# Reordered instruction lists around the state update and in the first item of a three-layer graph GRU

### Which function is being tuned?

```python
def _gru_cell(inp, h, w_ih, w_hh, b_ih, b_hh):
    gi = inp @ w_ih.T + b_ih
    gh = h @ w_hh.T + b_hh
    i_r, i_z, i_n = jnp.split(gi, 3, axis=-1)
    h_r, h_z, h_n = jnp.split(gh, 3, axis=-1)
    r = jax.nn.sigmoid(i_r + h_r)
    z = jax.nn.sigmoid(i_z + h_z)
    n = jnp.tanh(i_n + r * h_n)
    return (1.0 - z) * n + z * h

# x: (32, 512, 256) float32, adj: (32, 512, 512) int32, weight: (3, 256, 256)
h = jnp.maximum(_layernorm(x, axis=-1), 0.0)
A = (adj != 0).astype(x.dtype)
for i in range(3):
    m = jnp.einsum('bnd,de->bne', h, weight[i])
    aggr = jnp.einsum('bst,bsd->btd', A, m)
    h = _gru_cell(aggr, h, w_ih, w_hh, b_ih, b_hh)
return x + h
```

### Which lines change?

In items 5 and 0 `shared_sum` and `shared_sum_n` stand ahead of `renew` instead of behind it. GpSimd makes the low part of T1 before the low part of the state's sums (`th24_low`) in every item. The statistics of the next pair's layernorm come first in the lists of items 1 and 3 (before: late in items 0 and 3 in all pairs but the first, where they were in 1 and 3), their mean and variance after `shared_sum_n`; `ln_offset` goes from item 1 to item 2. In the first item VectorE's agg sums and low parts come before the biases, the last raw weight blocks before `shared_sum`, `ln_offset` behind both forms, GpSimd's `rstd` behind the low parts of T1 and T2, and ScalarE's last raw blocks before it copies m5; two z gates come before the state's high part.

```diff
--- before.py
+++ after.py
@@ -525,9 +525,10 @@
                                    ALU.add).then_inc(fin_summed, 1)
 
             def first_item():
+                ta_low(0, 0, T1)
                 th24_low(0, 0)
-                ta_low(0, 0, T1)
                 ta_low(0, 0, T2)
+                rstd(0, 1)
                 formh_low(2)
                 form_low(2)
                 ta_low(0, 0, T3)
@@ -540,8 +541,8 @@
 
             def item(p, q, first, last):
                 l, m = q // 2, q % 2
+                ta_low(p, q, T1)
                 th24_low(p, q)
-                ta_low(p, q, T1)
                 ta_low(p, q, T2)
                 if first and q % 2 == 0:
                     forms_low(l, 2)
@@ -558,7 +559,7 @@
                     fin_sum(p - 1, m)
                 if l == LAYERS - 1 and not last:
                     ln_lo(p + 1, m)
-                if q in (1 if first else 0, 3) and not last:
+                if q in (1, 3) and not last:
                     rstd(p + 1, q // 2)
                 if first and q % 2 == 1 and l + 1 < LAYERS:
                     forms_low(l + 1, 0)
@@ -578,7 +579,6 @@
             formh_low(1)
             th13_low(0, 0)
             form_low(1)
-            rstd(0, 1)
             first_item()
             pair(0, first=True)
             with pool.Fori(1, PAIRS - 1) as p:
@@ -687,12 +687,16 @@
                     act.wait_ge(form_ready, FORMS * (forms + 1))
                     act.activation(wx_hi[:, forms, 3:3 + FORMS, :, :], form_sb[:, :, :, :],
                                    ACT.Copy).then_inc(form_hi_ready, 1)
+                if weights:
+                    z_gate(c22_sb, 1, 1)
+                    z_gate(a_ps, 0, 0)
                 if not last:
                     act.wait_ge(u3_ready, items(p, q))
                     act.wait_ge(u3n_ready, items(p, q))
                     th13_high(*following(p, q))
-                z_gate(c22_sb, 1, 1)
-                z_gate(a_ps, 0, 0)
+                if not weights:
+                    z_gate(c22_sb, 1, 1)
+                    z_gate(a_ps, 0, 0)
                 act.wait_ge(pre_ready[0][0], items(p, q))
                 act.wait_ge(pre_ready[0][1], items(p, q))
                 tanh(0)
@@ -709,6 +713,8 @@
                 copy_m1n(0, 0)
                 formh_high(2)
                 form_high(2)
+                rawh_high_last()
+                raw_high_last(0)
                 copy_m5(0, 0)
                 copy_m5n(0, 0)
                 ta_high(0, 0, T3)
@@ -717,10 +723,9 @@
                 form_high(3)
                 ta_high(0, 0, T4)
                 ln_hi(0, 1)
-                rawh_high_last()
-                raw_high_last(0)
                 act.activation(prod_sb[:, 1, :, :], prod_sb[:, 1, :, :], ACT.Copy,
                                scale=wx_scale[:, 0:1]).then_inc(wx_scaled, 1)
+                act.wait_ge(biases_ready, 2)
                 act.wait_ge(rz11_ready, 1)
                 r_gate(a_ps, 0, 0)
                 gates_second(0, 0, False, weights=1)
@@ -836,7 +841,6 @@
             for n in range(10, WPRODS):
                 copy_product(n)
             form_high(1)
-            act.wait_ge(biases_ready, 2)
             first_item()
             pair(0, first=True)
             with act.Fori(1, PAIRS - 1) as p:
@@ -1025,12 +1029,6 @@
                 dve.tensor_tensor(c22n_sb[:, :, :], bn_ps[:, :, :], m5n_sb, ALU.add).then_inc(c22n_ready, 1)
 
             def first_item():
-                ta1_sum(0, 0)
-                low_agg(0, 0, 0)
-                ta2_sum(0, 0)
-                low_agg(0, 0, 1)
-                ta3_sum(0, 0)
-                ta4_sum(0, 0)
                 first_statistics(1)
                 first_mean(1)
                 for k in (2, 3):
@@ -1038,14 +1036,13 @@
                     if k == 2:
                         dve.wait_ge(prod_ready, WPRODS)
                     make_form(0, k)
-                    if k == 2:
-                        ln_offset(0, 1)
+                rawh_low_last()
+                raw_low_last(0)
+                ln_offset(0, 1)
                 shared_sum(0, 0)
                 shared_sum_n(0, 0)
                 dve.wait_ge(adj_loaded[1], 16)
                 make_mask(1)
-                rawh_low_last()
-                raw_low_last(0)
                 corner_sum(0, 0)
                 corner_sum_n(0, 0)
                 dve.wait_ge(formh_lo_ready, FORMS)
@@ -1069,9 +1066,13 @@
                 l, m = q // 2, q % 2
                 ended, coming = before(p, q), following(p, q)
                 early = first and q < ITEMS - 1
-                ahead = q in (1 if first else 0, 3) and not last
-                offset = q in (2 if first else 1, 4) and not last
+                ahead = q in (1, 3) and not last
+                offset = q in (2, 4) and not last
                 g = q // 2
+                if ahead:
+                    dve.wait_ge(x_loaded[g], loads(p + 1))
+                    ln_statistics(g)
+                    dve.wait_ge(ln_stats, SC * graphs(p + 1, g))
                 dve.wait_ge(ta_lo_ready[T1], items(*ended))
                 ta1_sum(p, q)
                 dve.wait_ge(n21_ready, items(*ended))
@@ -1086,17 +1087,27 @@
                 dve.wait_ge(ta_lo_ready[T3], items(*ended))
                 ta3_sum(p, q)
                 weigh(*ended, first)
-                renew(*ended, first)
-                shared_sum(p, q)
+                if q in (0, ITEMS - 1):
+                    shared_sum(p, q)
+                    shared_sum_n(p, q)
+                    renew(*ended, first)
+                else:
+                    renew(*ended, first)
+                    shared_sum(p, q)
                 if q < ITEMS - 1 or not last:
                     dve.wait_ge(th13_lo_ready, items(p, q))
                     th13_sum(*coming, early)
-                shared_sum_n(p, q)
+                if q not in (0, ITEMS - 1):
+                    shared_sum_n(p, q)
+                if ahead:
+                    ln_mean_var(g)
+                    dve.wait_ge(ln_aggr, SC * graphs(p + 1, g))
+                    ln_eps(g)
                 dve.wait_ge(n11_ready, items(p, q))
                 gate_n(p, q, 0, 0, an_ps)
                 pre_n(p, q, 0, 0, an_ps)
                 if offset:
-                    ln_offset(p + 1, (q - 1) // 3 if not first else (q - 2) // 2)
+                    ln_offset(p + 1, (q - 2) // 2)
                 corner_sum(p, q)
                 corner_sum_n(p, q)
                 if first and q % 2 == 1 and l + 1 < LAYERS:
@@ -1115,17 +1126,9 @@
                     dve.wait_ge(fin_summed, graphs(p - 1, q - 1))
                     add_half(q - 1, 0)
                 pre_n(p, q, 1, 1, c22n_sb)
-                if ahead:
-                    dve.wait_ge(x_loaded[g], loads(p + 1))
-                    ln_statistics(g)
-                    dve.wait_ge(ln_stats, SC * graphs(p + 1, g))
                 dve.wait_ge(n12_ready, items(p, q))
                 gate_n(p, q, 0, 1, pn_ps)
                 pre_n(p, q, 0, 1, pn_ps)
-                if ahead:
-                    ln_mean_var(g)
-                    dve.wait_ge(ln_aggr, SC * graphs(p + 1, g))
-                    ln_eps(g)
                 if l == LAYERS - 1 and not last:
                     dve.wait_ge(adj_loaded[m], loads(p + 1))
                     make_mask(m)
@@ -1254,14 +1257,20 @@
             dve.wait_ge(prod_ready, 2 * PER_LAYER)
             make_form(0, 1)
             rawh_low_top()
+            ta1_sum(0, 0)
+            low_agg(0, 0, 0)
             raw_low_top(0)
+            th13_sum(0, 0, True)
+            ta2_sum(0, 0)
+            low_agg(0, 0, 1)
+            th2_sum(0, 0, True)
+            th4_sum(0, 0, True)
+            ta4_sum(0, 0)
+            ta3_sum(0, 0)
             dve.wait_ge(b_loaded, 32)
             dve.tensor_tensor(bsum[:, :], bih_sb[:, :], bhh_sb[:, :], ALU.add).then_inc(biases_ready, 1)
             dve.tensor_scalar(bhn[:, :], bhh_sb[:, 2 * DC:3 * DC], gate_scale[:, 0:1], None,
                               ALU.mult).then_inc(biases_ready, 1)
-            th13_sum(0, 0, True)
-            th2_sum(0, 0, True)
-            th4_sum(0, 0, True)
             dve.wait_ge(biases_ready, 2)
             first_item()
             pair(0, first=True)
```

### Where does the old version spend its time?

The page is one execution under the profiler, slowest core; times in us unless marked ns, Lnnn a source line. Parts: engine busy times, 40 slices in busy tenths (PEclk is TensorE's granted clock), DMA queues, the critical chain, the costliest instruction groups (busy, mean ns, idle before and its releaser), DMA issues.

```text
span 1766.5 us, 37303 instructions
## 1 busy us (share of the span) xinstructions
PE 1691.8 (96%) x13739; PEld 1343.5 (76%) x13739; DVE 1549.4 (88%) x2801; ACT 1279.8 (72%) x2502; POOL 1034.7 (59%) x820
## 2 busy tenths in 40 slices
PE   7899999999999999999999999999999999999997
PEld 5677878777777787777778787777777878787776
DVE  6999889898988989889898898989889898898877
ACT  5777776867777677777777768677777777767665
POOL 4557466475655647566475655647556475664643
PEclk9999999999999999999999999999999999999998
DMA  4334333433343434343343333333434343333231
GB/s 149 84 73 108 72 85 92 95 92 94 60 109 83 102 81 88 89 90 90 92 100 86 71 96 96 96 84 66 114 74 106 78 91 90 84 92 76 43 85 49
DMA packets 337870, 154.80 MB, mean 88 GB/s; under 512 B 270672, under 2 KB 321104, under 8 KB 337744
## 3 DMA queue, kind: packets, MB, share of 16 engines
q1 hardware_dynamic: 337744, 152.88, 36.5%
HBM read 69.47 MB, written 16.78 MB: 49 GB/s over the span
## 4 chain that ended last, share of the span: by engine, by line
PE 65%; DVE 11%; POOL 10%; ACT 5%; issue 5%; DMA 3%; SPq 0%; DVEq 0%; ACTq 0%; POOLq 0%
PE agg_ps L1344 8%; PE agg_ps L1346 8%; PE b_ps L1297 5%; PE b_ps L1299 5%; PE b_ps L1300 5%; PE p_ps L1297 3%; PE p_ps L1300 3%; PE p_ps L1299 3%; PE a_ps L1300 3%; PE a_ps L1297 3%; PE a_ps L1299 3%; DVE r_sb L977 3%; POOL nat_lo L518 3%; POOL prod_sb L470 3%; PE bn_ps L1299 2%
## 5 line engine op out<-in xcount | busy, mean ns | idle before, releaser
L482 POOL TENSOR_TENSOR ta_lo<-ta_sb,ta_hi 128x256 f16<-128x256 f32 x384 | 307.1, 802 | 239.9 <-ACT ta_hi L613 237.8
L1344 PE MATMUL agg_ps<-mask,nat_hi 128*128 128x512 f16 x768 | 291.2, 379 | 5.6 <-DMA nat_lo<-hT_lo 5.6
L1346 PE MATMUL agg_ps<-mask,nat_lo 128*128 128x512 f16 x768 | 291.1, 379 | 0.0
L488 POOL TENSOR_TENSOR th_lo<-th_sb,th_hi 128x512 f16<-128x512 f32 x96 | 115.8, 1206 | 256.6 <-ACT th_hi L618 256.6
L476 POOL TENSOR_TENSOR hT_lo<-hT,hT_hi 128x1024 f16<-128x1024 f32 x95 | 206.4, 2173 | 92.4 <-ACT hT_hi L608 92.4
L1297 PE MATMUL b_ps<-th_hi,wh_hi 128*128 128x256 f16 x576 | 157.5, 273 | 32.2 <-DVE p_ps L1009 30.8
L637 ACT ACTIVATE n_sb<-n_sb,bih_sb,gate_unscale 128x512 f32<-128x512 f32 (+1 forms) x193 | 156.0, 809 | 40.5 <-DVE n_sb L962 40.4
L922 DVE SCALAR_TENSOR_TENSOR ta_sb<-agg_ps,c_sb 128x256 f32<-128x256 f32 x192 | 80.6, 420 | 113.1 <-ACT agg_hi L646 113.1
L613 ACT ACTIVATE ta_hi<-ta_sb 128x256 f16<-128x256 f32 x384 | 160.0, 417 | 0.9
L608 ACT ACTIVATE hT_hi<-hT 128x1024 f16<-128x1024 f32 x95 | 100.6, 1059 | 82.1 <-DVE hT L987 82.1
L1299 PE MATMUL b_ps<-th_lo,wh_hi 128*128 128x256 f16 x576 | 157.2, 273 | 0.0
(11 more groups left out here) (237 smaller groups left out, 6080.1 us busy)
## 6 DMA issues: line engine op xcount, KB each, us to landing
adj_in<-adj SPq DMA_DIRECT2D x32, 1024.0 KB, 7.8
x_in<-x SPq DMA_DIRECT2D x32, 512.0 KB, 4.1
x_out<-x SPq DMA_DIRECT2D x32, 512.0 KB, 4.9
out<-x_out SPq DMA_DIRECT2D x31, 512.0 KB, 3.2
nat_hi<-hT_hi SPq DMA_TRANSPOSE x64, 3.1
nat_lo<-hT_lo SPq DMA_TRANSPOSE x64, 3.1
stage<-w_t SPq DMA_DIRECT2D x3, 256.0 KB, 5.7
stage<-wih_t SPq DMA_DIRECT2D x2, 384.0 KB, 4.2
```

The costliest lines, as they stand in the source:

```text
L482: pool.tensor_tensor(ta_lo[:, k, :], ta_sb[:, k, :], ta_hi[:, k, :], ALU.subtract).then_inc(ta_lo_ready[k], 1)
L488: pool.tensor_tensor(th_lo[:, 0:2, :], th_sb[:, 0:2, :], th_hi[:, 0:2, :], ALU.subtract).then_inc(th13_lo_ready, 1)
L1344: pe.matmul(agg_ps[:, j, :], nat_hi[m][:, j, c, :], mask[m][:, c, :], start=c == 0, stop=False)
L1346: mm = pe.matmul(agg_ps[:, j, :], nat_lo[m][:, j, c, :], mask[m][:, c, :], start=False, stop=c == SC - 1)
```

### How fast was the old version?

| what | value |
|---|---|
| time, median of 3 runs | 1766.97 us (1766.3 to 1768.28) |
| the profiled execution's own time | 1768.27 us |
| its span | 1766.5 us, mean granted clock 0.995 |
| TensorE busy | 1691.8 us (96%) |
| VectorE busy | 1549.4 us (88%) |
| ScalarE busy | 1279.8 us (72%) |
| GpSimd busy | 1034.7 us (59%) |
| TensorE busy in 0 to 31 us | 25.42 us |
| TensorE busy in 31 to 76 us | 36.22 us, granted clock 0.92 |
| TensorE busy in 860 to 967 us, about one pair | 103.70 us of 107.00 us |

### Faster or slower?

Run time went up by 0.55%.

The changed kernel takes 1776.94 us (median of 4 runs, 1774.96 to 1779.94) against 1767.62 us before (1766.3 to 1768.44, 4 runs): a ratio of 1.0055, 95% interval 1.0037 to 1.0072. It is slower by about 9.3 us; 1731 us was forecast. The profiled execution is the fastest of the four, 1774.96 us, with a span of 1773.2 us beside 1766.5 us before.

The account below looks back on a forecast made before the run. The prediction took TensorE to bound the kernel, busy 103.70 of 107 us of a pair. Its terms, 26 + 7 - 3 + 6 = 36 us gained, gave 1731 us, 8 times in 10 between 1717 and 1748 us.

Parts of the forecast that it names:

- The shared sum comes about 1.4 us sooner: Items 5 and 0: the sum ahead of the state's last operation comes sooner, gaining 26 of 30.8 us of TensorE's waits.
- the sign: Whole kernel: the change was forecast to be faster, with chance 0.92; within 0.2% 0.04, slower 0.04.
- The delayed state goes only to the output in these two items: Items 5 and 0: no agg waits for the state; the first reset gate does, perhaps costing a few tenths of a microsecond a place.
- T1's low part first on GpSimd: GpSimd's list: making T1's low part ahead of the state's low part takes away 7 of 8.6 us of TensorE's waits.
- The start, 6 us gained: First item: without GpSimd's reciprocal root ahead, T1 comes about 4 us sooner; all the first list's changes gain 6 us.
- The statistics, a loss of 3 us: Items 1 and 3: they fill VectorE's idle time before agg; in item 3 they may delay the state agg needs, costing 3 us.
- The rival, 1778 us: Items 1 and 3: statistics, mean and variance delay the new state some 1.4 us each, 42 us in 15 pairs; slower 0.04.

### Why was the prediction wrong?

The main cause of the slower time is the shared sums ahead of the state's last operation, by themselves. With that part alone the kernel took 1778.25 us against 1767.55 us, and the whole change took 1776.94 us. It brought TensorE's matmuls of S3 (the product that needs the shared sum) forward and the new state back, and the new state has a reader that was not counted: GpSimd makes the state's low part and only then, in the order of its list, the low part of T4 (the last of agg's four block sums), which TensorE needs some 4 us after it begins S3. Before, T4 had 0.67 us to spare in item 0; after, TensorE waited 1.15 us for it. That this is the way of the loss was shown by one more edit: with T4 made ahead of the state's low part, and all else as with the sums moved alone, TensorE's waits for T4 and T3 (31.7 us, all but 0.3 us of them for T4) fell to 0.4 us and the time to 1765.55 us.

In the changed kernel's profiled execution, the fastest of its four, the loss stands at the two ends, 4.4 us in the first pair and 2.5 us in the last item. How the 9.3 us between the medians divide among the parts of the change is not shown, as the parts do not add up (see the point on the statistics).

Point by point:

- *The shared sum comes about 1.4 us sooner, and 26 of the 30.8 us of waits for it are gained.* This is the step that failed, and with it the sign. The waits did go, to 2.6 us, and with this part alone TensorE did begin S3 sooner, by 0.98 us in item 5. But the next thing that it waits for there, T4's low part, now came later: item 5 took 19.47 us instead of 19.38 us and item 0 18.52 us instead of 18.35 us, and 30.8 us of waits had become 31.7 us of others. With T4 freed the two items do get shorter, 18.67 and 17.70 us, but then 14.1 us of waits for agg's low part stand in items 1 and 2, and the gain that is left is 2.3 us (1765.55 against 1767.87 us), not 26. In the whole change item 5 is held by yet another wait: T1's low part first brings the shared sums and the state's last operation forward once more, that operation now runs beside T3's low part, which takes 1.65 us instead of 0.66 us, and TensorE waits 1.76 us for it.
- *"The delayed state goes only to the output in these two items", with a few tenths given back through the first reset gate.* True of the data and false of the lists. The state's high and low parts stand in the lists of ScalarE and GpSimd ahead of work that TensorE needs at once. The reset gate was a holder too, but a later one: with both T3 and T4 moved ahead of the state's low part and of GpSimd's addition for the next state, TensorE waited 35.9 us for the sum behind that gate, and the kernel took 1792.29 us.
- *T1's low part first on GpSimd, 7 of 8.6 us.* The mechanism was right, the waits went, and the time did not: 1768.27 against 1767.87 us with this alone. These waits lie in item 5, a few microseconds ahead of the point where TensorE waits anyway, and the later wait grew from 30.8 to 43.0 us in all.
- *The start, 6 us gained.* With the new lists of the start alone the kernel took 1770.1 against 1767.55 us, so the term is a loss of 2.5 us. T1 did come 3.2 us sooner. But in the next item TensorE stood idle for 2.60 us, soon after that the granted clock fell, and in the 4 us from 62 us TensorE did 21 matmuls where it had done 39. Two of ten executions showed no loss; whether the clock held in them is not known.
- *The end* was not in the sum. In the last item the late state starts its low part 2.5 us later than the rest of the kernel runs behind (6.9 against 4.4 us), and with the shared sums moved alone it is 2.5 us too. There the shared sum itself waited 1.34 us for TensorE, with the state behind it in VectorE's list.
- *The statistics, a loss of 3 us.* They were not run alone. In the changed kernel's trace items 1 and 3 take 17.21 us in most pairs, as before, and the wait for the transposed state fell from 5.6 to 2.8 us, so the loss does not show. The parts that were run alone add up to 10.7 + 2.5 + 0.4 = 13.6 us and the whole lost 9.3 us, so the statistics and what the parts do to each other may have given back some 4 us; which of the two stays open.
- *The rival, 1778 us,* came within 1.1 us of the measured time by luck. It had the new state of items 1 and 3 delayed by the statistics, while the runs show that of items 5 and 0 delayed by the shared sums. Its sum does not hold either: 42 us lost with little of the 30.8 us gained would be near 1809 us, and 1778 us comes out only if nearly all of the 30.8 us are gained.

### What carries over to other kernels?

A wait's row names the releaser that came last; before its time is counted as a gain, look up every other thing that the same instruction waits for, and when each was ready, and then the next wait behind it. An operation that is "only for the output" still stands in the lists of the engines that read it: follow each reader's list to what comes behind it there. And where VectorE and TensorE are both near full (here 88% and 96%), take a removed wait as moved until a run shows the time.

### What did the runs show of the hardware?

VectorE's and GpSimd's times on tiles in SBUF depend on each other. In the kernel before, the product in `weigh` took 2.93 us while GpSimd made its addition sum_h0, and 1.23 us in the first pair's item 1, where GpSimd did not work beside it; the state's last operation took 3.03 us in an item 5, beside sum_h0. In that item 5 GpSimd's addition ended at 889.92 + 3.11 = 893.03 us and VectorE's operation, begun at 891.07 us, at 894.10 us. With the shared sums moved alone the state's last operation came after that addition and took 1.31 us, and T3's low part, which had run beside it, 0.66 us instead of 1.65 us. The Trainium skill, page "SBUF — State Buffer", section "Who interferes with whom", says that a VectorE instruction with two inputs in SBUF contends with a GpSimd instruction that reads SBUF. This trace agrees, with 3.03 us beside 1.31 us, for an operation that also scales one of its inputs.

The granted clock fell at the start after a change of lists that gave TensorE no less work. With the new lists alone TensorE idled 2.60 us ahead of 58.41 us, began six matmuls 0.11 us apart, and was then mostly at the 1.2 GHz level until about 66 us (0.51 from 62 to 66 us); before, it idled 1.74 and 1.56 us in the same item and stayed at 2.4 GHz (1.00).
